# Two layers of image attention on eight cores: bias turns and sums of layer 0 moved, the maxima of layer 1 made in its attention loop

## The chip, the cores and the metric

The kernel runs on the 8 cores of one Trainium2 chip. The metric is the time of one execution in microseconds (us) of the slowest core. The profile is that of one execution; its rows are of core 2, the slowest, where no other core is named.

## The reference

`x` is 4 images of 32 x 32 tokens with 768 channels. Each of two layers normalises by groups of channels, attends with 12 heads of 64 and adds the result to `x`. Layer 0 attends over all 1024 tokens with a bias by relative row and column; layer 1 attends over a 7 x 7 neighbourhood.

```
x = x + L0(_gn(x))      q, k, v = x @ W + b
                        attn = softmax(q k / 8 + rel_bias_h + rel_bias_w);  out = (attn v) @ Wp + bp
x = x + L1(_gn(x))      q, k, v = x @ qkv_w.T
                        attn = softmax(q k / 8 over the 49 neighbours);     out = (attn v) @ out_w.T
```

## The kernel before

Two cores share an image. Each core computes layer 0 for all its 1024 tokens and layer 1 for its own 512 queries, whose neighbours lie within 608 keys. Nothing passes between cores. Every engine has its instructions written out in one order by hand (a function each for SyncE, GpSimd, ScalarE, VectorE and TensorE), and waits on semaphores for the others.

**Precision.** Products are made in three passes of rounded halves: an operand has a high half (ScalarE copies it with rounding: `w_hi`, `input_hi`, `out_hi`) and a low half (VectorE subtracts the high one: `w_lo`, `input_lo`, `out_lo`).

**Stages, each layer.** Statistics and normalisation; queries and keys (`project`, line 1462 to 1464 for each product); values (`project_v`); attention; output (`output`, in six blocks c of the heads, each of which waits for the low half of its pair of heads, `o_lo_ok`).

**Attention, layer 0.** The loop runs over 6 pairs of heads, and in a pair over 16 units (8 tiles of 128 keys for each half of the queries). A unit on TensorE is `scores` (8 matmuls, line 1610), on ScalarE `exponential` (line 955), on GpSimd an addition of the probabilities into `acc` (line 820; seven in each half), on TensorE again `values` (line 1670), four units at a time at u = 1, 5, 9 and 13. `sums` (line 1690) multiplies the finished `acc` by ones; `sums_copy` on ScalarE takes it out, and GpSimd may begin the next half only behind it. Scores of unit u wait for the exponential of unit u - 2; an exponential waits for the addition six units before, whose slot it takes.

**Maxima and shift.** The softmax needs the maximum of each query's row. TensorE makes the scores of a later pair once more (`maximum`, `head_maximum`, line 1535), VectorE reduces them (line 1182 in layer 0, 1171 in layer 1), `widen` copies them into a matrix, `shift` on TensorE (line 1580) turns it, and VectorE subtracts it from the bias. In layer 0 the maxima run one pair ahead and more; two units (9 and 10, in pair 0 also 8) have none. The bias of pair p + 2 is made ready during pair p on ScalarE: `bias_turn` twice (line 859) and `bias_first` (line 870). The first maximum of pair p + 2 is TensorE's at unit 11 of pair p and waits for `bias_first`.

**Attention, layer 1.** 6 pairs, 5 units each (a tile of keys each; 352, 320, 224, 224 and 96 queries wide). Four maxima a pair, 24 in all, stand amid the products of keys (`QK_MAX`, sixteen) and of values (`V_MAX[1]`, eight), two at a place, with two pairs of banks in turn. VectorE begins the sums (`begin_sums`, line 1260), GpSimd adds the rest (line 832). The sums are inverted (`invert`, line 1230) on VectorE, spread over the partitions by eight DMAs (`spread`, line 667; the last pair's by four of SyncE and four of ScalarE), and multiplied in (`normalise`, line 1237). `invert` of pair p waits until the DMAs of pair p - 2 have landed, as both use one buffer. `LATE` is how many pairs are normalised behind the loop.

Of the kernel before, what the change touches and what calls it, by code (L numbers as in the profile page):

```python
# [44 lines left out]
TILES = 2 * CT  # L45
# [20 lines left out]
LATE = 3  # L66
# [6 lines left out]
EARLY = 2  # L73
# [73 lines left out]
def maxima_around(p, u):  # L147
# [161 lines left out]
def build(nc, x_in, w_in, bqk_in, bv_in, bp_in, rel_in, onehot_src, block_in, mask_in, group_src, ident_in,  # L309
# [216 lines left out]
    def sums_bank(f, p, h):  # L526

        if f:
            return 1
        if p == LAST:  # L530
            return 0
        n = maxima_until(p + 1, 1) if h else maxima_until(p, 9)
        return (2 * n + 2) % 3
# [38 lines left out]
    with nc.Block() as block:  # L572
# [268 lines left out]
        def _(act):  # L841
# [166 lines left out]
            for p in range(PAIRS):  # L1008
                ahead = p + 2 < PAIRS
                for u in range(UNITS[0]):  # L1010
                    exponential(0, p, u)
                    if u == 1 and p:
                        out_copy(0, p - 1, 1)
# [4 lines left out]
                    if u in (5, 6) and ahead:  # L1018
                        bias_turn(p + 2, u - 5)
                    if u == 7 and ahead:  # L1020
                        bias_first(0, p + 2)
                    if u in (3, 13, 15) and p == LAST:
                        weight_hi(0, QK_CHUNKS + V_CHUNKS + (3, 13, 15).index(u))
                    if u == 8 and p < LAST:
                        widen(p + 1)
                    if u == SHIFT_AT and p < LAST:
                        bias_hi(p + 1)
                    if u == (10 if p == LAST else 9):
                        sums_copy(0, p, 0)
# [48 lines left out]
        def _(dve):  # L1078
# [86 lines left out]
            def maximum(f, p, k):  # L1165
# [3 lines left out]
                banks = mx if k % 2 == 0 else head_out  # L1169
                dst = max_col[:, p, t, :] if f else max_part[:, t, part, :]  # L1170
                nc.vector.reduce_max(dst, banks[:, :, 0:b - a], AX.X).then_inc(max_ok, 1)
                if f == 0 and k == UNITS[0] - 1:
                    dve.wait_ge(max_ok, 2 * QT)
                    columns(p)

# [76 lines left out]
            def begin_sums(p):  # L1252

                if p > 1:
                    dve.wait_ge(sum_mm, part_no(1, p - 2, 0))
                for u in FIRST_UNITS:
                    a, (c, d) = unit_at(1, u)[1], seen_and_new(u)[1]
                    dve.wait_ge(prob_ok, unit_no(1, p, u))
                    now = prob_at(unit_no(1, p, u) - 1)
                    nc.vector.tensor_copy(acc_at(1, p)[:, :, c:d], now[:, :, c - a:d - a]).then_inc(acc_begun, 1)  # L1260
# [16 lines left out]
            for i in range(CT):  # L1277
# [6 lines left out]
                if i == 1:  # L1284
# [37 lines left out]
            for at in range(V_GROUPS[0]):  # L1322
# [4 lines left out]
                for _ in range(V_MAX[0].count(at)):  # L1327
# [10 lines left out]
            for p in range(PAIRS):  # L1338
                for u in range(UNITS[0]):
# [10 lines left out]
                    if u == 5 and p:  # L1350
                        invert(0, p - 1, 1)
                    if u in (3, 13, 15) and p == LAST:
                        weight_lo(0, QK_CHUNKS + V_CHUNKS + (3, 13, 15).index(u))
                    if u == 13:
                        invert(0, p, 0)
                        if p:
                            normalise(0, p - 1, 1)
                    if p == LAST and u in (0, 2, 4, 6):
                        for h in range(2):
                            out_lo(0, u // 2, h)  # L1360
            for h in range(2):
                out_lo(0, LAST - 1, h)
            normalise(0, LAST, 0)
            invert(0, LAST, 1)
# [57 lines left out]
            for at in range(V_GROUPS[1]):  # L1422
                if at % CT == 4 and at // CT in O_WEIGHTS:
                    weight_lo(1, O_WEIGHTS[at // CT])
                for _ in range(V_MAX[1].count(at)):
                    maximum(1, made // OWN_QT, made % OWN_QT)
                    made += 1
# [5 lines left out]
            for p in range(PAIRS):  # L1433
                begin_sums(p)
                if p + 1 < PAIRS:
                    shift(1, p + 1)
                if p + 2 < PAIRS:
                    widen(p + 2)
                if p >= LATE:
                    normalise(1, p - LATE, 0)  # L1440
                if p:
# [17 lines left out]
        def _(pe):  # L1459
# [77 lines left out]
            def maximum(f, p, k):  # L1537

                banks_free()
                if maxima_issued[0] > 1:  # L1540
                    pe.wait_ge(max_ok, maxima_issued[0] - 1)
# [3 lines left out]
                a = maxima_issued[0] % 2 * 2  # L1545
# [28 lines left out]
            def shift(f, p):  # L1574
# [3 lines left out]
                banks_free()  # L1578
# [71 lines left out]
            def values(f, p, u):  # L1650
# [10 lines left out]
                else:  # L1661
                    bank, first, final = 2 + p % 2, u == 0, u == UNITS[1] - 1
                    if first:
# [3 lines left out]
                        pe.wait_ge(max_ok, maxima_issued[0])  # L1667
# [9 lines left out]
            def sums(f, p, h):  # L1677

                pe.wait_ge(added, adds_before(f, p) + (half_adds(p) * (h + 1) if f == 0 else ADDS[1]))
                banks_free()  # L1680
                maxima_read()
# [29 lines left out]
            def project_early(i):  # L1711
# [4 lines left out]
                for k, w in enumerate((w_hi[s], w_lo[s])):  # L1716
                    if i == 0 and k:
                        pe.wait_ge(w_first_ok, 1)
# [57 lines left out]
            pe.wait_ge(w_lo_ok, 1)  # L1776
            for i in range(EARLY, 4):
                for j in range(2):
                    project(0, j, i)
# [13 lines left out]
            for n in range(VN[0]):  # L1793
                v_ready(0, n)
                for i in range(CT):
                    project_v(0, n, i)
                    for _ in range(V_MAX[0].count(n * CT + i)):
# [8 lines left out]
            for p in range(PAIRS):  # L1806
                for u in range(UNITS[0]):
# [82 lines left out]
            for n in range(VN[1]):  # L1890
# [3 lines left out]
                for i in range(CT):  # L1894
# [3 lines left out]
                    for _ in range(V_MAX[1].count(n * CT + i)):  # L1898
                        maximum(1, made // OWN_QT, made % OWN_QT)
                        made += 1  # L1900
# [5 lines left out]
            for n, (p, u) in enumerate(every):  # L1906
# [7 lines left out]
                if u == 3 and p:  # L1914
                    sums(1, p - 1, 0)
            values(1, *every[-2])
# [104 lines left out]
```

## Time and profile before

| | us |
|---|---|
| median of 3 runs | 672.51 (671.55 to 672.68) |
| the profiled execution | 672.14 |
| its span on core 2 | 670.3 |
| spans of the eight cores | 667.2 to 670.3 |
| TensorE busy on core 2 | 650.7 (97%) |
| VectorE, ScalarE, GpSimd busy | 363.5, 275.5, 230.8 |

The span runs from the first instruction to the last. A row of a timeline gives the start from the span's begin, the duration, the engine and line, the operation with what it writes and reads, how many such in a row, and in brackets the idle time of the engine before it and who ended it. Matmuls overlap, so the distance of two starts and not the duration is what one costs. PE is TensorE, DVE VectorE, ACT ScalarE, POOL GpSimd, SPq the queue of SyncE. The stages of core 2: start to 27, queries and keys to 110, values to 202, attention of layer 0 to 448, its output to 480, queries and keys of layer 1 to 565, values to 602, its attention to 641, its output to 665.

### The profile page before, as it was taken

What the parts mean: (1) busy time and instruction counts of PE and PEld (TensorE: products, weight loads), DVE (VectorE), ACT (ScalarE), POOL (GpSimd) and SP (SyncE); (2) the same over time, 40 slices, a digit from 0 to 9 for tenths busy, and PEclk for the clock granted to TensorE, in tenths of its full rate; (3) what the DMA queues carried; (4) which work ended last, traced back from release to release, by engine and by line L of the source; (5) the groups of instructions that cost most, each with busy time, mean ns of one, the idle gap of its engine ahead of it and who ended that gap; (6) DMA issues with size and microseconds to landing.
All of it is one profiled execution on the core that took longest, in us unless ns stands there. A gap on an engine that the chain in (4) does not pass through costs nothing.

```text
span 670.3 us, 10312 instructions; the slowest of 8 cores (667.2 to 670.3 us)
## 1 busy us (share of the span) xinstructions
PE 650.7 (97%) x4144; PEld 465.2 (69%) x4144; DVE 363.5 (54%) x469; ACT 275.5 (41%) x323; POOL 230.8 (34%) x112
## 2 busy tenths in 40 slices
PE   9999999999999899999999998989999999999997
PEld 3677778888986454655555554447888988996676
DVE  4845443255456365675656756650666455416752
ACT  0533345233316647558475365541024221236530
POOL 0000000000006687896987979760011000005520
PEclk9999999999999899999999998989999999999999
DMA  8214545111046363461614437315501121111112
GB/s 249 85 47 173 122 156 133 48 44 48 1 64 95 58 104 61 68 107 39 103 37 68 76 88 149 77 41 163 203 41 49 47 80 63 48 51 57 38 48 94
DMA packets 51022, 55.68 MB, mean 83 GB/s; under 512 B 33824, under 2 KB 35872, under 8 KB 50976
## 3 DMA queue, kind: packets, MB, share of 16 engines
q1 hardware_dynamic: 50784, 54.91, 33.3%
q8 instruction: 33, 0.54, 0.3%
q10 hardware_dynamic: 192, 0.13, 0.1%
q14 instruction: 13, 0.11, 0.1%
HBM read 32.89 MB, written 7.91 MB: 61 GB/s over the span
## 4 chain that ended last, share of the span: by engine, by line
PE 76%; POOL 12%; ACT 4%; DVE 3%; issue 2%; DMA 2%; SPq 0%; POOLq 0%; ACTq 0%; DVEq 0%
PE score L1462 15%; PE score L1464 14%; PE score L1463 14%; POOL acc L820 12%; PE score L1610 10%; PE lot L1670 9%; PE lot L1535 6%; ACT prob L955 2%; PE lot L1690 2%; DMA xin<-x_t 2%; PE lot L1499 1%; PE lot L1462 1%; PE lot L1464 1%; PE lot L1463 1%; ACT b_lo_raw L859 1%
## 5 line engine op out<-in xcount | busy, mean ns | idle before, releaser
L820 POOL TENSOR_TENSOR acc<-acc,prob 128x1024 f32<-128x1024 f32 x68 | 167.6, 2465 | 11.6 <-ACT prob L955 2.5
L955 ACT ACTIVATE prob<-score 128x1024 f32<-128x1024 f32 (+4 forms) x126 | 114.1, 917 | 83.6 <-PE score L1610 82.7
L1182 DVE TENSOR_REDUCE max_part<-lot 128x1 f32<-128x512 f32 x160 | 104.1, 687 | 53.5 <-PE lot L1535 49.4
L1610 PE MATMUL score<-q_hi,k_both 64*128 64x512 f32 (+4 forms) x504 | 108.9, 390 | 8.2 <-ACT prob L955 8.2
L820 POOL TENSOR_TENSOR acc<-prob 128x1024 f32<-128x1024 f32 x12 | 33.1, 2762 | 215.6 <-ACT prob L955 186.4
L1670 PE MATMUL lot<-prob,v 128*64 128x512 f32 (+4 forms) x504 | 105.3, 552 | 1.9 <-ACT prob L955 1.9
L1610 PEld LDWEIGHTS score<-q_hi,k_both 64*128 64x128 f32 (+1 forms) x504 | 63.5, 185 | 31.1 <-ACT prob L955 15.2
L1535 PE MATMUL lot<-k_both,q_hi 64*128 64x512 f32 (+2 forms) x240 | 76.3, 408 | 0.6 <-issue 0.3
L1083 DVE TENSOR_TENSOR w_lo<-raw,w_hi 128x1536 fp32r<-128x1536 f32 x22 | 40.4, 1836 | 58.5 <-ACT w_hi L846 58.5
L1610 PE MATMUL score<-q_lo,k_both 64*128 64x512 f32 (+4 forms) x252 | 71.6, 369 | 0.0
L1670 PEld LDWEIGHTS lot<-prob,v 128*64 128x64 f32 (+1 forms) x504 | 32.1, 137 | 54.7 <-issue 40.8
L1535 PE MATMUL lot<-onehot,b_hi 64*128 64x512 f32 x192 | 64.5, 392 | 0.0
L1610 PE MATMUL score<-packed,key_block 64*128 64x512 f32 x192 | 63.0, 395 | 0.0
L832 POOL TENSOR_TENSOR acc<-acc,prob 128x384 f32<-128x384 f32 (+2 forms) x24 | 24.1, 1002 | 112.6 <-DVE acc L1260 108.0
L1462 PE MATMUL score<-in_b,w_hi 128*128 128x512 f32 x136 | 53.8, 396 | 0.6 <-DVE in_a L1162 0.5
L1463 PE MATMUL score<-in_a,w_hi 128*128 128x512 f32 x136 | 53.0, 390 | 0.0
L1464 PE MATMUL score<-in_b,w_lo 128*128 128x512 f32 x136 | 52.9, 389 | 0.0
L1535 PEld LDWEIGHTS lot<-k_both,q_hi 64*128 64x128 f32 x240 | 35.5, 184 | 22.5 <-issue 11.5
L846 ACT ACTIVATE w_hi<-raw 128x1536 fp32r<-128x1536 f32 x24 | 35.5, 1480 | 32.8 <-DMA raw<-weights 32.8
L940 ACT ACTIVATE v<-score 128x256 f32<-128x256 f32 (+1 forms) x38 | 14.6, 384 | 75.5 <-PE score L1464 75.4
L1462 PE MATMUL score<-w_hi,in_b 128*128 128x256 f32 x144 | 42.4, 295 | 0.0
L1463 PE MATMUL score<-w_lo,in_b 128*128 128x256 f32 x144 | 40.7, 282 | 0.0
(141 smaller groups left out, 1261.8 us busy)
## 6 DMA issues: line engine op xcount, KB each, us to landing
raw<-weights SPq DMA_DIRECT2D x24, 768.0 KB, 5.1
g_mem<-g SPq DMA_DIRECT2D x6, 1024.0 KB, 5.0
packed<-b_hi SPq DMA_DIRECT2D x96, 64.0 KB, 2.4
packed<-b_lo SPq DMA_DIRECT2D x96, 64.0 KB, 2.4
kept<-r_mem SPq DMA_DIRECT2D x24, 128.0 KB, 3.2
xr<-x_t SPq DMA_DIRECT2D x6, 512.0 KB, 6.6
xin<-x_t SPq DMA_DIRECT2D x5, 512.0 KB, 8.5
b_lo_raw<-g_mem SPq DMA_DIRECT2D x12, 128.0 KB, 4.2
```

The costliest lines, as they stand in the source:

```text
L820: nc.gpsimd.tensor_tensor(acc[:, :, :], with_, now, ALU.add).then_inc(added, 1)
L832: nc.gpsimd.tensor_tensor(into[0:keys, :, c:d], into[0:keys, :, c:d], now[0:keys, :, c - a:d - a], ALU.add).then_inc(added, 1)
L846: nc.scalar.activation(w_hi[s][:, :, :], raw[s][:, :, :], ACT.Copy).then_inc(w_hi_ok, 1)
L955: nc.scalar.activation(prob_at(ug, keys, b - a), score[0:keys, slot_at_unit(f, ug), :, 0:b - a], ACT.Exp, scale=SCALE).then_inc(prob_ok, 1)
L1083: nc.vector.tensor_tensor(w_lo[s][:, :, :], raw[s][:, :, :], w_hi[s][:, :, :].bitcast(F32), ALU.subtract).then_inc(w_lo_ok, 1)
L1182: nc.vector.reduce_max(max_part[:, t, part, h:h + 1], lot[:, (2 * n + h) % 3, :], AX.X)\
L1462: nc.tensor.matmul(out, w[0], a[0], start=first, stop=False)
L1463: nc.tensor.matmul(out, w[0], a[1], start=False, stop=False)
L1464: return nc.tensor.matmul(out, w[1], a[0], start=False, stop=last)
L1535: return nc.tensor.matmul(lot[:, bank, 0:b - a], w, x, start=(e == 0), stop=(e == 1))
L1610: return nc.tensor.matmul(out_of(h), w, x, start=(k == 0), stop=(k == parts - 1))
L1670: last = nc.tensor.matmul(lot[rows_of(h), bank, at:at + b - a], (v1 if f else v)[0:keys, t, p * 128 + 64 * h:p * 128 + 64 * h + 64], prob[ ...
```

## The change

- The start: `EARLY` 4, so that TensorE takes all four first tiles by `project_early`; the low half of the rest of the first weights is made one tile later.
- Layer 0: `bias_turn` at units 1 and 5 (in pair 0 at 5 and 9), `bias_first` at unit 9 (in pair 0 at 10). `sums` of a pair's first half stand ahead of the shift, both after two of unit 9's four values; they stood behind the shift and all four.
- The end of layer 0: the scaled output of pair 4 is copied and its low half made behind the last exponential; of the low halves of pairs 0 to 3, two pairs stay in the last pair's units (6 and 9), the others move behind it. The reciprocal of the last pair's first half moves ahead of a weight.
- Layer 1: the maxima of pairs 0 and 1 stay amid the keys, in four places; those of pairs 2 to 5 are made in the attention loop (`LOOP_MAX`: at units 3 and 4 two of the pair after the next, at units 0 and 1 the other two of the next pair), all in banks 0 and 1. The sums go to the output's bank, at unit 4 for 3. A sum is inverted two pairs later instead of one, `LATE` is 4, the last weight's low half goes from pair 1 to pair 4.

```diff
-LATE = 3
+LATE = 4
-EARLY = 2
+EARLY = 4
-QK_MAX = [j * CT + i for j in range(8, TILES) for i in (1, 1, 4, 4)]
-V_MAX = ([12 + 9 * (k // 2) for k in range(2 * QT)],
-         [2 + 9 * (k // 2) for k in range(PAIRS * OWN_QT - len(QK_MAX))])
+QK_MAX = [j * CT + 3 for j in range(8, TILES) for _ in range(2)]
+V_MAX = [12 + 9 * (k // 2) for k in range(2 * QT)]
+LOOP_MAX = {0: (1, 2), 1: (1, 3), 3: (2, 0), 4: (2, 1)}
...
                 h = PARTS[f] - 1
+                out_copy(f, LAST, h)
+                if f == 0:
+                    out_hi(f, LAST - 1, 1)
+                sums_copy(f, LAST, h)
                 if f == 0:
                     out_hi(f, LAST, 0)
-                out_copy(f, LAST, h)
-                sums_copy(f, LAST, h)
...
                     exponential(0, p, u)
+                    if ahead and u in ((1, 5) if p else (5, 9)):
+                        bias_turn(p + 2, int(u == (5 if p else 9)))
+                    if ahead and u == (9 if p else 10):
+                        bias_first(0, p + 2)
...
-                    if u in (5, 6) and ahead:
-                        bias_turn(p + 2, u - 5)
-                    if u == 7 and ahead:
-                        bias_first(0, p + 2)
...
-                    if u == 14 and p:
+                    if u == 14 and 0 < p < LAST:
                         out_hi(0, p - 1, 1)
...
+            normalise(0, LAST - 1, 1)
+            for q in range(2, LAST - 1):
+                for h in range(2):
+                    out_lo(0, q, h)
+            out_lo(0, LAST - 1, 0)
             normalise(0, LAST, 0)
+            out_lo(0, LAST - 1, 1)
             invert(0, LAST, 1)
...
             for p in range(PAIRS):
-                begin_sums(p)
-                if p + 1 < PAIRS:
-                    shift(1, p + 1)
-                if p + 2 < PAIRS:
-                    widen(p + 2)
+                for u in range(UNITS[1]):
+                    if u == 2 and p + 1 < PAIRS:
+                        shift(1, p + 1)
+                    loop_maximum(p, u)
+                    if u == 1 and 0 < p < LAST:
+                        widen(p + 1)
+                    if u in FIRST_UNITS:
+                        begin_sums(p, u)
+                    if u == 3 and p > 1:
+                        invert(1, p - 2, 0)
                 if p >= LATE:
                     normalise(1, p - LATE, 0)
-                if p:
-                    invert(1, p - 1, 0)
                 if p >= LATE:
                     out_lo(1, p - LATE, 0)
-                if p == 1:
+                if p == 4:
                     weight_lo(1, CHUNKS - 1)
+            invert(1, LAST - 1, 0)
             invert(1, LAST, 0)
...
-                banks_free()
+                in_loop = f and p > 1
+                banks_free(int(bool(in_loop)))
                 if maxima_issued[0] > 1:
-                    pe.wait_ge(max_ok, maxima_issued[0] - 1)
+                    pe.wait_ge(max_ok, maxima_issued[0] - (0 if in_loop else 1))
...
-                a = maxima_issued[0] % 2 * 2
+                a = 0 if in_loop else maxima_issued[0] % 2 * 2
...
                             if e == SHIFT_AT - 3 and p < LAST:
+                                sums(0, p, 0)
                                 shift(0, p + 1)
                             values(0, p, e)
-                        if u == 9 and p < LAST:
-                            sums(0, p, 0)
...
-                if u == 3 and p:
+                if u == 4 and p:
                     sums(1, p - 1, 0)
+                ahead, k = LOOP_MAX.get(u, (0, 0))
+                if ahead and 1 < p + ahead < PAIRS:
+                    maximum(1, p + ahead, k)
```

How the instructions stand, at three places (rows of the kernels' order, with what each waits for). TensorE in pair 0 of layer 0, behind the scores of unit 9: `prob,v` are values of a unit's two heads, `ident,max_wide` the shift, `acc,ones` the sums. Before:

```order
L1670 MATMUL lot<-prob,v 64x512 [waits prob_ok]
L1670 MATMUL lot<-prob,v 64x512
L1580 MATMUL lot<-ident,max_wide_106 128x128 [waits half_max_ok,shifted,max_ok,wide_ok]
L1580 MATMUL lot<-ident,max_wide_106 128x128 x7
L1670 MATMUL lot<-prob,v 64x512 [waits prob_ok]
L1670 MATMUL lot<-prob,v 64x512
L1670 MATMUL lot<-prob,v 64x512 [waits prob_ok]
L1670 MATMUL lot<-prob,v 64x512
L1690 MATMUL lot<-acc,ones 32x256 [waits max_ok,half_max_ok,shifted,added]
L1690 MATMUL lot<-acc,ones 32x256 x3
```

With the change:

```order
L1684 MATMUL lot<-prob,v 64x512 [waits prob_ok]
L1684 MATMUL lot<-prob,v 64x512
L1707 MATMUL lot<-acc,ones 32x256 [waits max_ok,half_max_ok,shifted,added]
L1707 MATMUL lot<-acc,ones 32x256 x3
L1592 MATMUL lot<-ident,max_wide_106 128x128 [waits half_max_ok,shifted,max_ok,wide_ok]
L1592 MATMUL lot<-ident,max_wide_106 128x128 x7
L1684 MATMUL lot<-prob,v 64x512 [waits prob_ok]
L1684 MATMUL lot<-prob,v 64x512
L1684 MATMUL lot<-prob,v 64x512 [waits prob_ok]
L1684 MATMUL lot<-prob,v 64x512
```

The sums went from behind the shift and two more units' values to ahead of them; `added` is GpSimd's count.

TensorE in layer 1's loop, pair 2, units 1 and 2, with the change: `k_both,q_hi` and `onehot` into `lot` are a maximum, `ident,wide` the shift of pair 3.

```order
L1684 MATMUL lot<-prob,v_64 64x224 [waits prob_ok]
L1684 MATMUL lot<-prob,v_64 64x224
L1684 MATMUL lot<-prob,v_64 64x96 [waits prob_ok]
L1684 MATMUL lot<-prob,v_64 64x96
L1546 MATMUL lot<-k_both,q_hi 128x320 [waits max_ok,half_max_ok,sums_out,shifted]
L1546 MATMUL lot<-k_both,q_hi 128x320
L1546 MATMUL lot<-onehot,b_lo_92 128x320 x2
L1622 MATMUL score<-q_hi,k_both 128x224 [waits prob_ok]
L1622 MATMUL score<-q_hi,k_both 128x224 x3
L1622 MATMUL score<-q_lo,k_both 128x224 x2
L1622 MATMUL score<-b_hi_96,onehot 128x224 x2
L1592 MATMUL lot<-ident,wide_65 128x128 [waits shifted,half_max_ok,sums_out,max_ok,wide_ok]
```

Before, neither maxima nor their waits for `max_ok` stood here; the scores of unit 2 followed the values of unit 1 directly. The last maximum of pair 3 now lies one score unit ahead of the shift that needs it.

VectorE at the end of layer 1's attention: `recip<-sums` inverts, `kept<-kept` normalises, `q_lo` is a low half. Before, from pair 5's normalisation on:

```order
L1237 TENSOR_TENSOR kept_67<-kept_67 128x512 [waits out_copied,recip_in0]
L1230 RECIPROCAL recip_57<-sums_56 128x256 [waits recip_in0,sums_out]
L1249 TENSOR_TENSOR q_lo<-kept_67,q_hi 128x512 [waits o_hi_ok]
L1230 RECIPROCAL recip_57<-sums_56 128x256 [waits recip_in1,sums_out]
L1237 TENSOR_TENSOR kept_67<-kept_67 128x512 [waits out_copied,recip_in1]
L1249 TENSOR_TENSOR q_lo<-kept_67,q_hi 128x512 [waits o_hi_ok]
```

With the change, from unit 3 of pair 5 on:

```order
L1237 RECIPROCAL recip_57<-sums_56 128x256 [waits recip_in1,sums_out]
L1244 TENSOR_TENSOR kept_67<-kept_67 128x512 [waits out_copied,recip_in1]
L1256 TENSOR_TENSOR q_lo<-kept_67,q_hi 128x512 [waits o_hi_ok]
L1237 RECIPROCAL recip_57<-sums_56 128x256 [waits recip_in0,sums_out]
L1237 RECIPROCAL recip_57<-sums_56 128x256 [waits recip_in1,sums_out]
L1244 TENSOR_TENSOR kept_67<-kept_67 128x512 [waits out_copied,recip_in0]
L1256 TENSOR_TENSOR q_lo<-kept_67,q_hi 128x512 [waits o_hi_ok]
```

One more reciprocal, that of pair 3 (the first row), stands behind pair 5's copies; the last one's wait `recip_in1` is for the DMAs that it sends.

## Rows read from the trace of the kernel before

**Rows 1.** The page, busy time of TensorE.
```profile
PE 650.7 (97%) x4144; PEld 465.2 (69%) x4144; DVE 363.5 (54%) x469; ACT 275.5 (41%) x323; POOL 230.8 (34%) x112
```

**Rows 2.** Spans and granted clock of three cores.
```profile
core 2: 670.3 us, clock 0.992
...
core 4: 668.7 us, clock 0.997
...
core 7: 667.2 us, clock 1.000
```

**Rows 3.** Who TensorE waited for (total us, times, longest), core 2.
```profile
PE score L1610 <- ACT prob L955: 8.2, 10, 1.9
...
PE lot L1690 <- POOL acc L820: 1.7, 1, 1.7
```

**Rows 4.** Window after a wait (length, PE, PEld, DVE, ACT, POOL busy, granted clock, DMA).
```profile
219.80:223.60 3.80, 3.80 (x14) 1.69 (x16) 0.00 (x0) 3.80 (x4) 3.54 (x2) 0.55 0.75 118
```

**Rows 5.** Timeline of TensorE, start (start, duration, instruction, idle before and releaser).
```profile
27.93 0.47 PE L1462 MATMUL score<-in_b,w_hi 128*128 128x512 f32 x1 [0.54 <-DVE in_a L1162]
```

**Rows 6.** Timeline, layer 0, pair 0: GpSimd, TensorE, ScalarE.
```profile
208.52 14.96 POOL L820 TENSOR_TENSOR acc<-acc,prob 128x1024 f32<-128x1024 f32 x6
...
217.50 0.40 PE L1610 MATMUL score<-packed,key_block 64*128 64x512 f32 x2
...
218.73 1.02 ACT L955 ACTIVATE prob<-score 128x1024 f32<-128x1024 f32 x1
219.78 1.06 ACT L870 ACTIVATE b_hi<-b_lo_raw 128x1024 fp32r<-128x1024 f32 x1
...
219.80 1.04 PE L1610 MATMUL score<-q_hi,k_both 64*128 64x512 f32 x4 [1.91 <-ACT prob L955]
```

**Rows 7.** Timeline, layer 0, pair 2: GpSimd and TensorE.
```profile
289.90 2.40 POOL L820 TENSOR_TENSOR acc<-prob 128x1024 f32<-128x1024 f32 x1 [0.87 <-PE lot L1690]
292.44 12.48 POOL L820 TENSOR_TENSOR acc<-acc,prob 128x1024 f32<-128x1024 f32 x5
...
305.67 0.73 PE L1610 MATMUL score<-q_hi,k_both 64*128 64x512 f32 x4 [1.53 <-ACT prob L955]
...
306.80 1.94 PE L1670 MATMUL lot<-prob,v 128*64 128x512 f32 x8
308.67 1.11 PE L1580 MATMUL lot<-ident,max_wide 128*128 128x128 f32 x8
```

**Rows 8.** Timeline of TensorE, the last unit of layer 0.
```profile
447.13 1.08 PE L1670 MATMUL lot<-prob,v 128*64 128x512 f32 x4 [1.89 <-ACT prob L955]
```

**Rows 9.** Timeline, layer 1, maxima amid keys and values: TensorE, VectorE.
```profile
537.63 0.30 PE L1464 MATMUL score<-in_a,w_lo 128*128 128x304 f32 x1
...
538.58 0.41 PE L1462 MATMUL score<-in_a,w_hi 128*128 128x304 f32 x1
...
574.36 0.41 PE L1535 MATMUL lot<-k_both,q_hi 64*128 64x320 f32 x2 [0.30 <-DVE max_col L1171]
...
574.96 0.82 DVE L1171 TENSOR_REDUCE max_col<-lot 128x2 f32<-128x640 f32 x1 [0.23 <-PE lot L1535]
```

**Rows 10.** Timeline of TensorE, layer-1 attention loop, pair 2.
```profile
615.06 0.46 PE L1610 MATMUL score<-q_hi,k_both 64*128 64x320 f32 x4
615.74 0.77 PE L1670 MATMUL lot<-prob,v 128*64 128x224 f32 x8
```

**Rows 11.** End: VectorE, TensorE, and the spreading DMAs (line L667).
```profile
645.39 1.75 DVE L1230 RECIPROCAL recip<-sums 128x256 f32<-128x256 f32 x1 [2.65 <-ACT sums L907]
...
650.41 0.69 DVE L1249 TENSOR_TENSOR q_lo<-kept,q_hi 128x512 fp32r<-128x512 f32 x1 [2.72 <-ACT q_hi L918]
...
650.41 0.39 PE L1462 MATMUL score<-q_hi,w_hi 128*128 128x512 f32 x1
...
L667 SPq DMA_DIRECT2D kept<-recip x44: 507/591/1668, 615.8 to 650.0; - x44
...
DMA to landing us min/median/max: 1.8/1.9/3.6
```

More of the change, by code:

```diff
@@ L1168, in maximum @@
                 dve.wait_ge(max_mm, max_no(f, p, k))
-                banks = mx if k % 2 == 0 else head_out
+                banks = mx if k % 2 == 0 or f and p > 1 else head_out
                 dst = max_col[:, p, t, :] if f else max_part[:, t, part, :]
@@ L1250, in out_lo, with begin_sums @@
                                             ALU.subtract).then_inc(o_lo_ok, 1)
-            def begin_sums(p):
-                if p > 1:
+            def begin_sums(p, u):
+                if p > 1 and u == 0:
                     dve.wait_ge(sum_mm, part_no(1, p - 2, 0))
[L1256 to L1260, printed above, removed]
+                a, (c, d) = unit_at(1, u)[1], seen_and_new(u)[1]
+                dve.wait_ge(prob_ok, unit_no(1, p, u))
+                now = prob_at(unit_no(1, p, u) - 1)
+                nc.vector.tensor_copy(acc_at(1, p)[:, :, c:d], now[:, :, c - a:d - a]).then_inc(acc_begun, 1)
             def onehot_round(f):
@@ L1326, in _ @@
                     weight_lo(0, QK_CHUNKS + 2)
-                for _ in range(V_MAX[0].count(at)):
+                for _ in range(V_MAX.count(at)):
                     maximum(0, 0, made)
@@ L1424, in _ @@
                     weight_lo(1, O_WEIGHTS[at // CT])
-                for _ in range(V_MAX[1].count(at)):
-                    maximum(1, made // OWN_QT, made % OWN_QT)
-                    made += 1
                 if at == V_WIDE[1]:
@@ L1666, in values @@
                         pe.wait_ge(out_copied, part_no(f, p - 2, 0) if p > 1 else last_part(0, LAST))
-                        pe.wait_ge(max_ok, maxima_issued[0])
+                        pe.wait_ge(max_ok, max_of_layer_1(1))
+                        if p > 1:
+                            pe.wait_ge(sums_out, part_no(f, p - 2, 0))
                 at = 0 if f == 0 else a
@@ L1679, in sums @@
                 pe.wait_ge(added, adds_before(f, p) + (half_adds(p) * (h + 1) if f == 0 else ADDS[1]))
-                banks_free()
-                maxima_read()
+                if f and p < LAST:
+                    pe.wait_ge(out_copied, part_no(f, p, 0))
+                else:
+                    banks_free()
+                    maxima_read()
                 parts = [acc_at(f, p)]
@@ L1716, in project_early @@
                 for k, w in enumerate((w_hi[s], w_lo[s])):
-                    if i == 0 and k:
-                        pe.wait_ge(w_first_ok, 1)
+                    if k and i in (0, 2):
+                        pe.wait_ge((w_first_ok, w_lo_ok)[i // 2], 1)
                     for j in range(2):
@@ L1775, in _ @@
                 project_early(i)
[L1776 to L1779, printed above, removed]
             for j in range(2):
@@ L1796, in _ @@
                     project_v(0, n, i)
-                    for _ in range(V_MAX[0].count(n * CT + i)):
+                    for _ in range(V_MAX.count(n * CT + i)):
                         maximum(0, 0, made)
@@ L1897, in _ @@
                     project_v(1, n, i)
-                    for _ in range(V_MAX[1].count(n * CT + i)):
-                        maximum(1, made // OWN_QT, made % OWN_QT)
-                        made += 1
                     if n * CT + i == V_SHIFT[1]:
@@ L1913, in _ @@
                     shift(1, p + 1)
-                if u == 3 and p:
+                if u == 4 and p:
                     sums(1, p - 1, 0)
+                ahead, k = LOOP_MAX.get(u, (0, 0))
+                if ahead and 1 < p + ahead < PAIRS:
+                    maximum(1, p + ahead, k)
             values(1, *every[-2])
```

28 lines of the change are left out of this document (13 added, 15 removed).

## The prediction

> **What bounds the kernel now.** I read the page first: TensorE is busy 650.7 of 670.3 us [rows 1], so only two things can move the time: the idle time of TensorE and the number and spacing of its matmuls. The comparison of the cores comes next [rows 2]. The execution's 672.14 us are the 670.3 of core 2 and 1.8 around it; the others are shorter: core 4 has 668.7, core 7, whose clock never fell, 667.2. The waits of TensorE [rows 3] say who stops it: 8.2 us for ScalarE's exponentials, 1.7 for GpSimd's additions. The timelines then give each wait a place: 1.91 us in pair 0 of layer 0 [rows 6], about 1.5 in each of pairs 1 to 3 [rows 7], the one of 1.7 in pair 5, 1.89 before the last values [rows 8]. In layer 1 the loop of attention shows hardly any: its matmuls follow each other without a gap [rows 10].
>
> The clock is a second cost. After the wait in pair 0 the granted clock of core 2 was 0.55 over 3.8 us [rows 4], nearly all of it at 1.2 of 2.4 GHz, which costs 3.8 x 0.45 = 1.7 us. Core 7 had the same wait and no fall. Core 2's mean of 0.992 against 0.997 is (0.005 x 670) / 0.5 = 6.7 us more at the lower level, two more falls, 3.4 us. So a long idle time of TensorE may cost 1.7 us more, on some cores.
>
> **The change, part by part: layer 0.**
> *Start.* The low half of the first weights moves behind one more input, and TensorE takes tiles 2 and 3 in three passes. The wait of 0.54 us [rows 5] goes: VectorE reaches the same point with the same work, only in an order that TensorE can use. -0.5.
>
> *Pair 0.* The two turns of the bias move from units 5 and 6 to 5 and 9, so unit 9's scores can start at 217.7, directly behind those that began at 217.50, and not at 219.80 [rows 6]: -1.9. But the sums now stand ahead of the shift, after two values. From the start of the scores to the shift are 308.67 - 305.67 = 3.0 us [rows 7], so TensorE comes to the sums at 220.7. They need GpSimd's seventh addition, and GpSimd adds without a pause until 208.52 + 14.96 = 223.5 [rows 6]. TensorE waits 2.8. Before, the sums stood behind the shift and two more values and found it done. Behind the sums now wait the shift, the values and unit 10. A second wait is new: the first copy of the bias of pair 2 (bias_first) moves from unit 7 to behind the exponential of unit 10, and the first maximum of pair 2, which needs it, is TensorE's at unit 11. Between the scores of unit 10 and that maximum now lie one exponential of 1.02 and this copy of 1.06 [rows 6] and the steps between engines, some 0.2: 2.3 us, hidden by nothing. Pair 0: -1.9 + 2.8 + 2.3 = +3.2. Bounds: +1.5 if the exponential overlaps more, +3.5.
>
> *Pairs 1 to 3.* Turns at units 1 and 5 lie in stretches where ScalarE waits for TensorE's values, the copy at unit 9 beside the values of that unit. The 1.53 us [rows 7] go. The sums: GpSimd's first addition begins at 289.90, six are done at 292.44 + 12.48 = 304.9, the seventh 2.4 later at 307.3 [rows 7]. TensorE's scores would begin at 304.0 and the sums be reached 3.0 later, at 307.0. A wait of 0.4 with the step. 3 x (-1.5 + 0.4) = -3.3. Here bias_first stands early enough, the maximum still at unit 11.
>
> *Pair 4* has no turns to lose, and the same 0.4 to wait: +0.4. *Pair 5*: the wait of 1.7 for GpSimd [rows 3] is for the second half of pair 4. That half starts with the sums, which come about 2.5 us earlier against TensorE's own work, and fewer operations of VectorE run beside it since the low halves of the outputs leave units 0, 2 and 4. All of it should go: -1.7 (bound: -0.5). *Last unit*: the exponential waited behind a scaled output that VectorE had queued; that copy moves behind it, so the 1.89 us [rows 8] go: -1.9. What is late next, the low halves of pairs 2 to 4, is made beside eight blocks of the output product. Layer 0: -0.5 + 3.2 - 3.3 + 0.4 - 1.7 - 1.9 = -3.8.
>
> **Layer 1.**
> *Removed.* Of twelve places where two maxima interrupt the products, eight go. One costs the step from 537.63 to 538.58 less a normal 0.14, 0.8 us [rows 9]; seven at 0.85 are 5.9, and the eighth, where both maxima waited, cost 1.7. -7.7.
>
> *Added work.* The 16 maxima stand in the attention loop. A maximum is four matmuls of a shape of which a score unit has eight, and those take 615.74 - 615.06 = 0.68 us [rows 10]: 0.34 each, a little less for the narrow ones, +5.2.
>
> *Added waits.* In the loop every maximum goes to the same two banks, and waits until VectorE has read the one before. From the start of one to the start of the next: 0.60 to the reduction, 0.82 in it, 0.2 back [rows 9], 1.6 us. Where only one score unit lies between, TensorE has 0.34 + 0.68 = 1.0 us of work and waits 0.6: five places (units 3 to 4 of pair 0, 0 to 1 of pairs 1 and 3, the turn into pairs 2 and 4), 3.0. The shift of the next pair at unit 2 needs the last of its maxima, made at unit 1, read and widened: 1.6 + 0.4 (I price that cast at half a reduction) is 2.0 against 1.0 of work in pairs 2 and 4: 2.0; in pairs 1 and 3 two values lie between, 0.4. The maximum behind a shift waits until it is subtracted: 1.4 over pairs 0, 1 and 3. In pair 3 the reciprocal of 1.75 us stands between VectorE's reductions: 0.4. The two waits of 0.2 at the sums go at unit 4: -0.4. Sum +6.8. Bounds: 3.4, if half is covered by steps that TensorE has anyway, and 9.
>
> *End.* The reciprocal of pair 3 moves from pair 4 to unit 3 of pair 5, and that of pair 5 waits for the eight spreading DMAs of pair 3. They are issued 0.6 us apart and land 1.9 after [rows 11]: 4.4 + 0.6 + 1.9 = 6.9 behind the end of that reciprocal, which itself, begun behind VectorE's copies of pair 5, comes about 0.9 before the loop ends (an estimate: VectorE reaches it some 2.6 before that end, and it takes 1.75). So the last reciprocal starts 5.7 us behind the loop's end and not 4.1. With one pair more kept for the end (LATE), the low half of pair 2 now takes the place that pair 3's had: done 5.7 behind that reciprocal's start (645.39 to 651.10). It is ready at 11.4, and the third block of the output product wants it at 9.1 (650.41, with the loop ended at 641.3). +2.3 (bounds 0 and 4, by the slowest landing, 3.6). Layer 1: -7.7 + 5.2 + 6.8 + 2.3 = +6.6.
>
> **The clock.** Core 2 had three falls. The new waits of 2.8, 2.3 and 2.3 us are each longer than the 1.91 that brought one. I count two and a half on the slowest core: -0.8. In layer 1's loop I count none, since pairs 1 to 3 of layer 0 waited 1.5 us each without a fall. The Trainium skill's page TensorE: Matmul & The Clock Gate (A second HAM failure mode: psum-queue depth-cycling) speaks against that: small idle times between groups of matmuls that go through the banks can make the clock go down and up repeatedly. By that rule the sum would be the last rival's, 683.0; by the rows it is the one below, and the trace before shows no such thing.
>
> Sum: -3.8 + 6.6 - 0.8 = +2.0, so 674.1 in the terms of the profiled execution. It lay 0.4 below the median of 672.51, so I say 674.5.
>
> **The rivals.**
> *Faster: the loop of layer 1 takes the maxima nearly free.* For it: the reductions total 16 x 0.82 on a VectorE that is half idle [rows 1], and the seams saved are measured. Against: one pair of banks, and a shift that needs the last of four. It decides if TensorE idles under 3.4 us in that loop and the third block finds its operand. 674.5 - 3.4 - 2.3 = 668.8.
>
> *No change: the clock falls once a core.* Cores 4 and 7 show that it may. 674.5 less 1.5 x 1.7 is 671.9.
>
> *Slower by more: the turns don't do what they should.* A turn of 2 us at unit 1 stands ahead of the copies of output and sums; if TensorE's values wait for them the 1.5 us stay in three pairs: 679.0. Against: ScalarE is idle there for over 3 us.
>
> *The clock goes down in the loop.* Each pair there gets new waits of up to 1.0 us. One fall of 1.7 us in each of five pairs would be 8.5 us: 683.0. For it speak their number, against it that waits of 1.5 us brought none.
>
> **How the numbers follow.** Forecast 0.39 (own range 672.5 to 677.5), faster 0.27, no change 0.25, turns 0.05, clock in the loop 0.04. A measurement of this kernel tells 0.2%, 1.3 us, from no change. Faster 0.27, within it 0.25, slower 0.48. The range is 668.5 to 679.0: it leaves out 683 and what lies beyond the ends.
>
> **What would show it.** In the profile of the changed kernel: no wait of 1.5 for the exponentials in pairs 1 to 3; a wait of 2.8 for GpSimd in pair 0 and one of 2.3 for ScalarE at its unit 11; none before the last values; six to seven us of waits for VectorE in layer 1's loop, which grows by 12; a wait at the third block of the last product. If the loop grows by under 8 us, or pair 0 is not longer, the prediction is wrong.

## The result, and the profile after

The changed kernel takes 675.56 us (median; 675.38 to 676.23), the one before 672.12 beside it: a ratio of 1.0053 [1.0036, 1.0070]. It is slower, by about 3.5 us. All times, here and below, are of executions in the chip's normal state; a few fell into a slower one and are left out. TensorE's work is what it was, by the page:

```profile
PE 651.2 (97%) x4144; PEld 466.1 (69%) x4144; DVE 349.1 (52%) x469; ACT 277.1 (41%) x323; POOL 226.1 (34%) x112
```

The spans of the cores lie 5.5 us apart, and go with the granted clock:

```profile
core 3: 668.8 us, clock 0.997
core 4: 668.1 us, clock 0.997
...
core 7: 673.6 us, clock 0.989
```

Core 7, the slowest, waited for this (TensorE's waits: total us, times, longest):

```profile
PE lot L1707 <- POOL acc L819: 4.8, 6, 2.4
PE lot L1546 <- DVE max_col L1172: 2.9, 6, 0.6
PE score L1473 <- DVE q_lo L1256: 2.8, 1, 2.8
PE lot L1546 <- ACT b_hi L869: 2.3, 1, 2.3
PE score L1622 <- ACT prob L956: 2.1, 8, 0.6
PE lot L1592 <- DVE wide L1205: 1.9, 2, 0.9
```

Against [rows 3], the 8.2 us for the exponentials have become 2.1: the waits of 1.5 in pairs 1 to 3 and of 1.9 in pair 0 are gone. In their place stand the sums (first row), bias_first (fourth), the maxima and the shift of layer 1 (second, sixth) and the third block of the last product (third; 2.5 to 3.0 us on the eight cores). The timeline of TensorE on core 7 gives each its place:

```profile
219.44 0.60 PE L1684 MATMUL lot<-prob,v 128*64 128x512 f32 x2
222.45 1.08 PE L1707 MATMUL lot<-acc,ones 128*32 128x256 f32 x8 [2.42 <-POOL acc L819]
...
229.78 0.39 PE L1622 MATMUL score<-packed,key_block 64*128 64x512 f32 x2
232.43 0.76 PE L1546 MATMUL lot<-k_both,q_hi 64*128 64x512 f32 x1 [2.26 <-ACT b_hi L869]
...
606.52 0.41 PE L1546 MATMUL lot<-k_both,q_hi 64*128 64x320 f32 x2 [0.49 <-DVE max_col L1172]
...
608.30 0.42 PE L1546 MATMUL lot<-k_both,q_hi 64*128 64x320 f32 x2
...
610.26 0.66 PE L1592 MATMUL lot<-ident,wide 128*128 128x128 f32 x4 [0.95 <-DVE wide L1205]
...
652.13 0.80 PE L1473 MATMUL score<-q_hi,w_hi 128*128 128x512 f32 x1 [2.85 <-DVE q_lo L1256]
```

VectorE at the shift and at the end, same core. The reduction that begins at 608.92 reads the maximum made at 608.30; the cast follows and then TensorE's shift at 610.26: 1.96 us from the start of the maximum to the shift. At the end the reciprocal waits for the spreading DMAs, and the low half at 651.39 is what TensorE wants at 649.3:

```profile
608.92 0.82 DVE L1172 TENSOR_REDUCE max_col<-lot 128x2 f32<-128x640 f32 x1 [0.54 <-PE lot L1546]
609.78 0.43 DVE L1205 CAST wide<-max_col 128x512 fp32r<-128x512 f32 x1
...
646.31 1.75 DVE L1237 RECIPROCAL recip<-sums 128x256 f32<-128x256 f32 x1 [2.72 <-DMA kept<-recip]
...
651.39 0.69 DVE L1256 TENSOR_TENSOR q_lo<-kept,q_hi 128x512 fp32r<-128x512 f32 x1 [2.78 <-ACT q_hi L917]
```

The stretches behind the long waits, and the loop of layer 1, core 7 (columns as in [rows 4]):

```profile
222.10:228.90 6.80, 6.45 (x24) 2.75 (x24) 2.30 (x2) 1.44 (x2) 2.65 (x2) 0.50 0.10 15
232.40:235.70 3.30, 3.27 (x16) 2.83 (x18) 1.00 (x2) 0.34 (x1) 1.26 (x1) 0.50 0.58 93
602.00:641.00 39.00, 35.01 (x376) 23.49 (x373) 27.39 (x40) 17.18 (x34) 17.65 (x19) 1.00 0.08 23
652.20:655.60 3.40, 3.40 (x8) 2.72 (x9) 2.01 (x4) 1.26 (x2) 0.00 (x0) 0.50 0.07 19
```

Behind each of the three long waits the clock stood at 1.2 of 2.4 GHz, 13.6 us in all on this core: 6.8 us lost (a stretch of 3.4 us at the lower level, one fall, costs 1.7; the first was twice as long). The nine waits of 0.2 to 0.95 us in the loop of layer 1 brought none. (A "fall" is such a stretch of the clock at 1.2 GHz; one of 6.8 us counts as two.) Core 3 had the same waits in pair 0 and no fall there, but one at the third block, as had all eight cores:

```profile
222.10:228.90 6.80, 4.60 (x32) 2.21 (x32) 2.45 (x2) 3.41 (x4) 3.42 (x2) 1.00 0.14 21
...
647.60:650.90 3.30, 3.30 (x9) 2.58 (x8) 1.98 (x4) 1.23 (x2) 0.00 (x0) 0.50 0.04 10
```

With the starts of TensorE's stages the change can be read by stage (time from the trace's starts; core 7 of before, which had no fall, against core 3 of after, which had one at the end):

| stretch | before | after | difference | predicted |
|---|---|---|---|---|
| to the last values of layer 0 | 446.0 | 439.4 | -6.6 | -3.8 |
| output of layer 0, to the first product of layer 1 | 51.8 | 51.8 | 0 | 0 |
| products of layer 1 | 104.2 | 95.8 | -8.5 | -7.7 |
| its attention loop | 35.9 | 47.7 | +11.8 | +12.0 |
| behind the loop | 25.8 | 30.5 | +4.8, of which the fall 1.7 | +2.3 |

(The products run from layer 1's first product of keys to the loop's first values, so that the seams of the maxima lie in them.) (The last stretch less its fall is +3.1.) Free of falls the change is worth nothing: -6.6 - 8.5 + 11.8 + 3.1 = -0.2 us. What it costs on the slowest core are falls of the clock.

### The profile page after: what moved, and what is told of

Same layout as the page of the kernel before. It is cut to its first block, busy times and chain, and to the rows that moved or that the text cites. A ratio compares the mean times of both kernels' runs of the same rounds, so it can differ in the third digit from the quotient of the medians.

```text
span 673.6 us, 10310 instructions; the slowest of 8 cores (668.1 to 673.6 us)
## 1 busy us (share of the span) xinstructions
PE 651.2 (97%) x4144; PEld 466.1 (69%) x4144; DVE 349.1 (52%) x469; ACT 277.1 (41%) x323; POOL 226.1 (34%) x112
## 4 chain that ended last, share of the span: by engine, by line
PE 82%; POOL 9%; DVE 3%; ACT 2%; issue 1%; SPq 1%; DMA 0%; ACTq 0%; POOLq 0%; DVEq 0%
PE score L1473 14%; PE score L1474 13%; PE score L1475 13%; PE lot L1684 11%; PE score L1622 10%; POOL acc L819 9%; PE lot L1546 8%; PE score L1717 3%; PE lot L1707 2%; PE lot L1592 1%; ACT prob L956 1%; PE lot L1510 1%; PE lot L1473 1%; PE lot L1475 1%; PE score L1738 1%
## 5 line engine op out<-in xcount | busy, mean ns | idle before, releaser
L819 POOL TENSOR_TENSOR acc<-prob 128x1024 f32<-128x1024 f32 x12 | 28.6, 2382 | 203.7 <-ACT prob L956 185.5
L1546 PE MATMUL lot<-k_both,q_hi 64*128 64x512 f32 (+2 forms) x240 | 78.0, 417 | 6.0 <-DVE max_col L1172 2.9
L1473 PE MATMUL score<-in_b,w_hi 128*128 128x512 f32 x128 | 50.6, 395 | 0.1
L1474 PE MATMUL score<-in_a,w_hi 128*128 128x512 f32 x128 | 49.9, 390 | 0.0
L1475 PE MATMUL score<-in_b,w_lo 128*128 128x512 f32 x128 | 49.8, 389 | 0.0
```

The costliest lines, as they stand in the source:

```text
L819: nc.gpsimd.tensor_tensor(acc[:, :, :], with_, now, ALU.add).then_inc(added, 1)
L1473: nc.tensor.matmul(out, w[0], a[0], start=first, stop=False)
L1474: nc.tensor.matmul(out, w[0], a[1], start=False, stop=False)
L1475: return nc.tensor.matmul(out, w[1], a[0], start=False, stop=last)
L1546: return nc.tensor.matmul(lot[:, bank, 0:b - a], w, x, start=(e == 0), stop=(e == 1))
```

## The experiments

Ratios are to the kernel before. The first four share one set of runs of before (median 672.38), so do the next four (672.59) and the last two (672.28). The last two were made on another chip than the rest.

**1. Layer 0 alone.** Everything of layer 1 as before.

```diff
-LATE = 4
+LATE = 3
-QK_MAX = [j * CT + 3 for j in range(8, TILES) for _ in range(2)]
+QK_MAX = [j * CT + i for j in range(8, TILES) for i in (1, 1, 4, 4)]
...
-                ahead, k = LOOP_MAX.get(u, (0, 0))
-                if ahead and 1 < p + ahead < PAIRS:
-                    maximum(1, p + ahead, k)
```

> The change in layer 0 alone (start, turns, sums, end of layer 0), layer 1 as before. My theory: its terms sum to -3.8 us, and with the falls of the clock that the third block of the last product no longer brings, 667 to 669, ratio 0.993 to 0.996. Pair 0 still waits 2.4 and 2.3 us. Rival (all of the loss is pair 0's waits and its clock, layer 1 costs nothing): 674 or more, ratio 1.002 or more.

Measured 667.59 us, ratio 0.9929 [0.9914, 0.9944]: -4.8. Its cores again:

```profile
core 1: 665.8 us, clock 0.992
...
core 3: 660.6 us, clock 1.000
```

This is in the expected range, and the rival (a loss that is all of pair 0's making, 674 or more) is out. Core 3 had no fall; core 1 had three (one double), all behind pair 0's two waits. Core 3 comes to layer 0's last values at 439.6, 6.4 us ahead of core 7 of before; 2.6 more than I had counted. Most of the missing part is in a place that core 2's trace does not show, the sums of a pair's second half. Core 7 of before, timeline of TensorE and its waits:

```profile
330.21 0.64 PE L1690 MATMUL lot<-acc,ones 128*32 128x256 f32 x8 [0.60 <-POOL acc L820]
```

```profile
PE lot L1690 <- POOL acc L820: 3.5, 4, 1.7
```

Three such waits of 0.6 stand beside the one of 1.7, and core 2 has the one alone. Its lateness behind a fall may have hidden them, but that isn't shown: the eight cores of before have from one to four waits in this row, core 5 has four in spite of a fall in pair 0, and core 7 of run 2 has two without any fall. They are gone in run 1, where GpSimd starts its second half earlier. No run takes layer 0's parts (start, turns, end) from each other; what each gave is read from the waits.

**2. Layer 1 alone.** Layer 0 as before, the rest of the change as it is.

> The change in layer 1 alone, layer 0 as before. My theory: seams -7.7, maxima +5.2, waits in the loop +6.8, third block +2.3, a fall of the clock after it up to +1.7: 679 to 681, ratio 1.010 to 1.012. Rival (layer 1 costs nothing): 672, ratio 1.000.

Measured 678.28 us (675.98 to 679.93), ratio 1.0086 [1.0062, 1.0110]: +5.8, a little under the 679 to 681 that I expected; the rival (no cost) is out. On cores 3, 4 and 7 the products take 95.8, the loop 47.7 and the end 28.1, which is -8.5 + 11.8 + 2.3 = +5.6; no fall in these stages. Some cores (2, 5 and 6) have one at the third block. Together with run 1 this is 5.8 - 4.8 = +1.0 where the change measures +3.5. The parts don't add on the slowest core: the third block's wait is 2.0 here and 2.5 to 3.0 in the change, where it made all eight cores fall, and each kernel has falls of its own.

**3. Pair 0's sums back, 4. and bias_first back as well.** In pair 0 the sums stand behind the shift and all four values again; ScalarE's copy of them moves along. In run 4 bias_first is also made at unit 9.

```diff
                             if e == SHIFT_AT - 3 and p < LAST:
-                                sums(0, p, 0)
+                                if p:
+                                    sums(0, p, 0)
                                 shift(0, p + 1)
                             values(0, p, e)
+                        if u == 9 and p == 0:
+                            sums(0, 0, 0)
...
-                    if ahead and u == (9 if p else 10):
+                    if ahead and u == 9:
```

> The changed kernel with the sums of pair 0 behind the shift and all values of unit 9 again; all other pairs as changed. My theory: the wait of 2.4 us for GpSimd goes, the 2.3 at unit 11 stays: 2.4 less than the changed kernel, and where the first fall of the clock goes too, 4.1: ratio to the kernel before 0.999 to 1.002. Rival (GpSimd's additions set pair 0's pace, so the wait moves to a later sum): no change against the changed kernel, 1.005.

> As pair0_sums_back, and bias_first of pair 0 at unit 9 behind the turn, not behind the exponential of unit 10. My theory: both waits of pair 0 go, 4.7 us less than the changed kernel, and up to two falls of the clock, 3.4: 667.5 to 671, ratio 0.993 to 0.998. Rival (the copy at unit 9 delays the exponential of unit 10, and the wait at unit 11 becomes one at unit 12): as pair0_sums_back.

Measured 670.11 us, 0.9966 [0.9954, 0.9979], and 668.13, 0.9937 [0.9922, 0.9952]. The first takes 5.4 off the change, where I expected 2.4 to 4.1: its wait of 2.4 and two falls on the slowest core (1.7 each) of the four would be 5.8. The second takes 2.0 more: the wait of 2.26 is down to 0.5, and no core falls in pair 0, but its slowest core has a double fall (6.8 us) behind the third block. Already here the kernel is faster than before: the two waits that pair 0 got cost, with the falls behind them, more than the whole loss of the change. Pair 0 differs from the rest in that GpSimd, which had just begun, adds without a pause [rows 6].

**5. Three pairs at the end for four.**

```diff
-LATE = 4
+LATE = 3
```

> The changed kernel with one constant put back: three pairs are normalised behind layer 1's loop and not four. My theory (the third block of the last product waits for the low half of pair 2, since four pairs are left for the end): the wait of 2.85 us at the third block goes or shrinks under 0.5, and with it the clock fall of 1.7 us that follows it on every core: 2.9 to 4.6 less than the changed kernel's 675.6, so 671.0 to 672.7, ratio to before 0.998 to 1.000. Rival (it is the last reciprocal's wait for the spreading DMAs of pair 3 that sets the end, whatever stands ahead of the low halves): the wait moves to the fifth or sixth block and under 1 us is won.

Measured 671.48 us, ratio 0.9990 [0.9980, 1.0000]: 4.1 less than the change. The third block's wait is gone, and with it the fall on all cores. The end takes 25.8 us as before, but the loop 48.7 and not 47.7, for VectorE has normalisations to do in it once more (its waits, core 1; 2.9 in the change):

```profile
PE lot L1546 <- DVE max_col L1172: 3.8, 7, 0.9
```

So LATE 4 bought 1.0 us in the loop and paid 4.8 behind it.

**6. Short reductions in the loop.** They read half of the columns, so half of the keys are left out of the maxima of pairs 2 to 5.

```diff
-                nc.vector.reduce_max(dst, banks[:, :, 0:b - a], AX.X).then_inc(max_ok, 1)
+                n = (b - a) // 2 if f and p > 1 else b - a
+                nc.vector.reduce_max(dst, banks[:, :, 0:n], AX.X).then_inc(max_ok, 1)
```

> The changed kernel with VectorE's reductions in layer 1's loop reading only the first half of the columns: half of the keys are left out of the maxima of pairs 2 to 5; TensorE's work is as before. My theory (in the loop a maximum waits for the reduction of the one before, so its turnaround of 1.6 us sets the waits): a reduction gets 0.3 us shorter, each of the dozen waits of 0.14 to 0.95 idle shrinks by up to 0.3, 2.5 to 3.5 us in all: ratio to before about 1.000 to 1.002 against 1.0053. Rival (TensorE idles there since one kind of matmul gives way to another and the copies of ScalarE hold the banks): gaps stay as they are, ratio 1.004 to 1.006.

Measured 672.12 us, ratio 0.9993 [0.9978, 1.0007]: 3.4 less. TensorE's waits on core 3:

```profile
PE lot L1593 <- DVE wide L1206: 1.2, 2, 0.6
...
PE lot L1547 <- DVE max_col L1173: 0.8, 3, 0.4
```

4.8 us of waits for VectorE have become 2.0; the third block's wait is down from 2.8 to 2.0 on this core as well. So the loop's waits hang on the length of the reduction, and the rival, for which they would stay, is out. By the kernel's order a maximum in the loop waits for the reduction of the one before, as both use banks 0 and 1. No run gave the loop a second pair of banks, so how much of the waits that alone would save isn't shown.

**7. The best of both: layer 0 changed but for pair 0's two edits, layer 1 as before.**

> Layer 0 as changed, but in pair 0 the sums stand behind the shift and all four values and bias_first at unit 9; layer 1 wholly as before. My theory (the two waits of pair 0, 2.41 and 2.26 us idle, and the clock falls behind them are pure loss, and the turns of pairs 1 to 5 are pure gain): the run of layer 0 alone took 667.6; less 4.4 of waits, plus 0.5 that stays at unit 11, less one to three falls of 1.7 us on the slowest core: 661 to 664, ratio 0.984 to 0.988. No wait over 1 us of TensorE in layer 0's attention. First rival (the falls move to another place when these waits go, as cores fall once in a while anyway): 664.5 to 666. Second rival (the layer-1 change had helped the end of the kernel, and without it the old seams come back in full): above 666.

Measured 659.55 us, ratio 0.9814 [0.9794, 0.9835]: faster than either kernel, and 1.5 below the lower end of what I expected. Its waits on core 1, and its cores:

```profile
PE lot L1697 <- POOL acc L819: 2.3, 4, 0.6
PE score L1617 <- ACT prob L956: 2.2, 8, 0.6
```

```profile
core 1: 657.6 us, clock 1.000
...
core 4: 656.6 us, clock 1.000
```

No wait above 1 us is left in the attention and no core falls before the end of its work: the cores agree within 1 us, where those of before lie 3 apart. Against run 1 it is 8.0 us. There core 3, without a fall, took 660.6, which is 3 to 4 above the cores here: the two waits. The rest are the falls of run 1's slowest core, all three (5.1) where I had counted "one to three".

**8. The same, sums and shift one unit of values later in pairs 1 to 4.**

```diff
-                            if e == SHIFT_AT - 3 and p < LAST:
+                            if e == SHIFT_AT - 3 + (p > 0) and p < LAST:
```

> As the run named best, but in pairs 1 to 4 the sums and the shift stand behind three of unit 9's four values instead of two. My theory (the four waits of 0.5 to 0.6 us at the sums are for GpSimd's seventh addition, which one more unit of values, 0.43 us or more each, covers): four waits shorter by 0.4 to 0.55, 1.6 to 2.2 us less than best, ratio to best 0.997. Rival (the shift 0.5 later delays the bias that the maxima and scores of the next pair wait for, or GpSimd's second half starts later and its last addition is late): the same as best or slower by up to 2 us.

Measured 658.23 us, ratio 0.9799 [0.9778, 0.9820]; against run 7, -1.3 us, a little less than the 1.6 to 2.2 expected. The four waits of 0.55 are gone, which is 2.2; 0.4 comes back as a longer wait for an exponential in pair 4 (0.33 to 0.70), the other 0.5 I can't place. This is the fastest version.

**9. Layer 1's change on top of run 8, three pairs at the end. 10. The same with short reductions** (which leave out half of the keys as in run 6).

> Layer 0 as in the run named best_sums_later, layer 1 as changed (maxima of pairs 2 to 5 in the attention loop), but three pairs normalised behind the loop and not four. My theory (parts add: the changed layer 1 alone cost 5.9, and three pairs at the end took 4.1 off the changed kernel, of which 1.7 was the fall of the clock that came with the wait): 658.2 + 5.9 - 2.9 to 4.1 = 660 to 661.2, ratio 0.982 to 0.985, slower than best_sums_later: moving the maxima costs even where the end is mended. Rival (what is saved at the products, 8.5 us, is worth more than the loop's growth once nothing else disturbs): below 658, ratio under 0.979.

> As the run named loop_maxima_on_best, and VectorE's reductions of layer 1's loop read half of the columns: half of the keys are left out of the maxima of pairs 2 to 5. Theory (the turnaround of the one pair of banks is the price of the maxima in the loop; the changed kernel's loop shrank by some 2.9 us with short reductions): 2.5 to 3.2 us less than loop_maxima_on_best, so 657 to 658.5: level with best_sums_later, and a faster reduction would bring the idea to even and not beyond it. Rival (with the end mended the shorter loop only makes the reciprocals at the end late): under 1 us less.

Measured 666.37 us, ratio 0.9913 [0.9898, 0.9928], and 660.62, 0.9829 [0.9814, 0.9843]. Neither theory nor rival of run 9 had this: 5 us more than the upper end. The cores tell why:

```profile
core 1: 659.6 us, clock 1.000
core 2: 664.8 us, clock 0.992
```

The windows behind the loop's last shift, core 2 and core 1, and the timeline of core 2 ahead of it:

```profile
600.00:620.00 20.00, 16.73 (x176) 11.39 (x176) 14.23 (x23) 7.85 (x16) 7.50 (x8) 1.00 0.10 26
620.80:631.00 10.20, 10.20 (x58) 6.01 (x60) 6.54 (x7) 2.53 (x5) 3.71 (x4) 0.50 0.11 27
...
620.80:631.00 10.20, 10.20 (x112) 6.21 (x109) 9.30 (x11) 5.47 (x12) 5.88 (x7) 1.00 0.10 28
```

```profile
615.93 0.41 PE L1548 MATMUL lot<-k_both,q_hi 64*128 64x320 f32 x2 [0.48 <-DVE max_col L1174]
...
618.68 0.41 PE L1548 MATMUL lot<-k_both,q_hi 64*128 64x320 f32 x2 [0.90 <-DVE max_col L1174]
...
620.62 0.80 PE L1594 MATMUL lot<-ident,wide 128*128 128x128 f32 x3 [0.94 <-DVE wide L1207]
```

Without one wait over 1 us, but with waits of 0.48, 0.90 and 0.94 within 5 us, the clock went to 1.2 GHz for 10.2 us on cores 2 and 6 (5.1 us lost) and for 3.4 on three more. Cores 0, 1 and 3, with the same waits, had none and took 659.6 to 660.3; 5.1 more is 664.7 to 665.4, and cores 2 and 6 took 664.8 and 664.3. Free of falls the parts stand as in the stage table: products -8.5, loop +12.7 (48.65 for 35.9), end 0, so +4.2. With short reductions the loop takes 45.5: +1.1, and falls of 3.4 us stay on two cores. The rival of run 10 is out: its 5.7 us are more than the 2.5 to 3.2 expected, for beside the 3.2 that the loop gives, the slowest core has one fall for three. (Both together would be 6.6; between the slowest cores of the two profiles it is 664.8 - 658.4 = 6.4.) Even with half of the reduction gone, moving the maxima loses 2.0 to 2.4 us against run 8 (by the ratios and by the medians, as the chips differ).

## Why the prediction was right, and where it wasn't

The call (slower, 674.5 us) held, and 675.56 lies in its range. That it came within 1.1 us is in part luck. Between the spans of the slowest cores the change is +3.3: layer 0 -6.6, layer 1 +6.4, the clock +3.5. Against the predicted -3.8, +6.6 and -0.8 layer 0 is off by 2.8 and the clock by 4.3, with opposite signs. About 2 us of each are the same thing, waits that core 2 of before didn't have and a core without falls did.

- **Layer 1's loop.** Predicted 5.2 of work and 6.8 of waits, 12 in all; measured +11.8. The main places and sizes are as named: five of 0.5 to 0.6, the two shifts in pairs 2 and 4 0.95 each. Run 6 shows that the reductions set them. Right in the sum, but not in its parts: TensorE's waits there are 2.9 + 1.9 + 0.5 = 5.3, and 0.4 of old ones went, so waits gave some 5 us for 6.8 and the matmuls some 7 for 5.2.
- **Seams.** -7.7 predicted, -8.5 measured. The size was off by 0.8.
- **Third block.** Predicted 2.3, measured 2.5 to 3.0 with the change and 2.0 with layer 1 alone. Run 5 shows the cause as named. What I did not see is the fall behind it on every core. The loss at the end is 4.8.
- **Pair 0.** The sums' wait was put at 2.8 and measured 2.42, bias_first's at 2.3 and measured 2.26. Runs 3 and 4 show each alone. Right in place and size, free of the clock.
- **Pairs 1 to 4.** The exponentials' waits went as said; the sums wait 0.55 and not 0.4 each.
- **Layer 0's sum**, -3.8, is the term that was mis-sized: -6.6 measured between fall-free cores. I read [rows 3, 7] of core 2 alone, and cores with an undisturbed clock had three waits of 0.6 more to lose. About 1 us remains that I can't place.
- **The clock**, -0.8, is the step that failed. I counted two and a half falls on the slowest core; it had four's worth (one double), where core 2 of before had three: +1.7. Nor did I see that in the kernel before a fall costs less than 1.7. Core 2 with three lies 3.1 above core 7 with none, not 5.1: its waits for GpSimd are 1.8 shorter (1.7 for 3.5) and those for the exponentials 0.2 (8.2 for 8.4). That its lateness made them so is argued and not shown (run 1 above). In the changed kernel core 7 lies 5.5 above core 4 with three falls more: there are no such waits there to take them up. Free of falls the change is -0.2; 1.7 for one fall more and 1.8 to 2.0 for the full price of the three old ones make the 3.3 us between the two spans.
- **The rivals.** The faster one falls with the loop's measured growth. The turns do what they should. The fourth, that the clock goes down in the loop, did not happen in the changed kernel (clock 1.00 from 602 to 641), and I had argued that waits of 1.5 us brought no fall. Run 9 shows a fall behind waits of 0.95 at most, on five of eight cores. The Trainium skill's page TensorE: Matmul & The Clock Gate (A second HAM failure mode: psum-queue depth-cycling) says that small idle times between groups of matmuls, where they go through banks in turn, can make the clock fall and recover. The change's trace doesn't show it. Run 9's shows the clock fall once behind such a series and come back, though in its loop all maxima go to one pair of banks. My case against it, that waits of 1.5 us brought no fall, doesn't hold in general.

## What to carry to other kernels

Where TensorE is 97% busy on eight cores, the time is that of the unluckiest clock: here a wait of about 2 us or more cost itself and, on some core, a fall of 1.7 us or a double one (in the kernel before, one of 1.9 us did on six of eight cores). Take out the longest waits first; without any above 1 us in the attention the layer-0 change was worth 12.5 us and not 5. Here, work moved from a place that gave two pairs of banks in turn to one with a single pair waited for the other engine's reduction nearly each time. Read the trace of a core whose clock did not fall beside that of the slowest: it can show waits that the slow one doesn't have.

## What the runs showed of the hardware

- With the same waits, cores differ: idle times of 2.4 and 2.3 us brought none, one, two or three falls' worth of time on different cores, another set of cores in each execution. The slowest of eight was near the worst case each time (run 1: 665.6 to 665.9 in all four executions, cores without falls near 660.5).
- Stretches at the lower level lasted 3.4, 6.8 or 10.2 us on single cores.
- The length of the idle time alone doesn't decide. At the third block 2.5 to 3.0 us brought a fall on all eight cores in the changed kernel, 2.7 to 3.0 on five of them in run 4, 2.0 on three in run 2, and 2.0 to 2.2 on all eight in run 6.
- A series of idle times of 0.5 to 0.95 us in the loop brought falls on five cores in run 9 and none in the changed kernel, whose waits there are the same but for one (0.90 ahead of the last shift), which it doesn't have. Run 5 has that wait too, and none of its cores fell there. What else decides it is open.
